# A small transformer on one core: order of the cross attentions' openings, where the first keys of layer 1 are made, and the softmax sums of the last passes

## Chip, cores and metric

One core of one Trainium2 chip runs the whole program in one launch. The metric is device time in microseconds (us), the median of several runs; all times below are us unless marked ns. The core has TensorE (PE, matrix products, with its weight loads as PEld), VectorE (DVE), ScalarE (ACT), GpSimd (POOL) and SyncE (SP, which issues the DMAs here).

## The reference, cut to what matters

Two layers work on 128 latent tokens of width 512. Layer 0 is cross attention, latent attention (MLA) and a mixture of three experts (MoE); layer 1 is cross attention, a state space block (SSM) and a feed forward block. Each starts with a layer norm and adds to `x`.

```python
# layer 0: 32 heads, 4 key/value heads, keys are the 2048 context tokens and the 128 latents (17 tiles of 128)
q = latents @ Wq; k = concat([context, latents]) @ Wk; v = ... @ Wv
attn = softmax(q @ k.T / sqrt(128)); x = x + (attn @ v) @ Wo
# layer 1: 32 heads, 8 key/value heads, keys are the context alone (16 tiles), with biases
q = layernorm(x) @ Wq + bq; k, v = split(ctx @ Wkv + bkv); x = x + softmax(q @ k.T / sqrt(128)) @ v @ Wo + bo
```

## The kernel before

Both cross attentions are one class, `Cross` (from L523). The heads are taken in eight groups of four, so that a tile of scores is 128 keys by 4 x 128 queries (128x512). `attention_plan` (L87) writes the order of all steps as one list, and every engine walks that one list in order (`walk`, L542) and does its own part of each step: so a step late in an engine's queue holds back every later step on that engine. The steps are:

- `WK`, `WV`: weights of a key or value head from the ring of DMA buffers are split in a high and a low part (ACT copies `wk_hi`, `wv_hi` at L743, L751; DVE subtracts `wk_lo`, `wv_lo`, L806). `CTX` n (layer 0) does the same for a block of 512 context tokens (`ctx_act_block` L490, `ctx_dve_block` L500).
- `K` c: keys of a block of 512 tokens on PE, three products for each of 4 chunks (`three_passes`, L474 to L476). `KOUT` evicts them (ACT L768 or L772, DVE). `V` k: values of two tiles, `VOUT` evicts them (ACT L780).
- `QA`, `QB`, `QC`: queries of four heads on PE (L641), `QCOL`, `QHI`, `QLO` scale and split them (DVE, ACT, DVE).
- `S` h, k: scores of a tile, three products, into one of two PSUM banks; it waits for the `MAX` of two tiles before. `KEEP` copies the scores to SBUF (ACT L788), `MAX` keeps the running maximum (DVE L869).
- `TURN`, `NEG`, `ROW`: the maximum over keys, spread over a bank; `SUB` (DVE L888) and `EXP` (ACT L793) make probabilities; `PV` (PE L701) multiplies them with values; `SUM` (POOL L937) adds them up, tile by tile, in `total`.
- After a group `COLS` (PE L710) sums `total` over its partitions: for each of four heads a 128x128 block of `total` is the stationary operand and one column of ones is moved. `INV` inverts, `SPREAD` (PE L716) spreads it, `OUT` scales the heads, `WOA`/`WO` (PE L726) and `XADD` (DVE) project them and add them to `x`.

In pass g the probabilities and `PV` of group g run beside the scores of group g + 1; a pass starts with the queries of the next group. The last pass (g = 7) has no scores beside it. Ahead of pass 0 stands the opening: in layer 0 all keys, all values and the first group's scores, in the order K, two V, four scores at a time, with `CTX` 2 and 3 ahead of two of those fours; in layer 1 keys 0 and 1, values 0, the queries, then four scores, keys and values in turn, while the last three V of eight stand in pass 0. 

Between MoE and the second cross attention stands a layer norm: `ln_dve` (statistics, a power on POOL, `xln`), `ln_pe` (L467, four transposes into bank 7, then a wait for `xlnT`), `ln_act` (L462). Before, `WK` of layer 1 comes behind that norm on every engine. PE waits in order, with weights loaded ahead:

```python
        def ln_pe(pe, n):
            pe.wait_ge(*reach("xln_ready", n + 1))
            for c in range(DC):
                mm = pe.transpose(banks[:, PV_BANK, c * P:(c + 1) * P], xln[:, c * P:(c + 1) * P], ident)
            mm.then_inc(sem("xln_turned"), 1)
            pe.wait_ge(*reach("xlnT_ready", n + 1))
```

Of the kernel before, what the change touches and what calls it, by code (L numbers as in the profile page):

```python
# [82 lines left out]
OUT_BANKS, MAX_BANK, WORK_BANKS = (2, 3), 4, (5, 6, 7)  # L83
DELAY = 2


def attention_plan(layer, tiles, per_kv, per_pair):  # L87
# [9 lines left out]
    def both(pair):  # L97
        return pair[0] + pair[1]

    def first_scores(c):  # L100
        units = [(0, k) for k in range(4 * c, min(4 * c + 4, tiles))]
        return [e for u in units for e in (("S", *u), ("KEEP", *u), ("MAX", *u))]

# [15 lines left out]

    plan, early_values = [], 0  # L120
    if layer == 0:
        plan += [("WK",), ("CTX", 0), ("WV",), ("CTX", 1)]
        for c in range(4):
            plan += both(keys(c)) + both(values(2 * c, -1)) + both(values(2 * c + 1, -1))
            plan += [("CTX", c + 1)] if 1 <= c < 3 else []
            plan += first_queries() if c == 0 else []
            plan += first_scores(c)
        plan += both(keys(4)) + both(values(8, -1)) + first_scores(4)
        early_values = 9
    else:  # L130
        plan += [("WK",), ("WV",)] + both(keys(0)) + both(keys(1)) + both(values(0, -1)) + first_queries()
        for c in range(4):
            plan += first_scores(c)
            plan += both(keys(c + 2)) if c < 2 else [("WK",)] if c == 2 else []
            plan += both(values(c + 1, -1))
        early_values = 5
    plan += boundary(-1, 0, [])

    for g in range(GROUPS):
        h = g + 1  # L140
        ahead = h < GROUPS
# [3 lines left out]
        first_values = list(range(early_values, value_steps)) if g == 0 else []  # L145
        for i in range(tiles + DELAY):
            k = i - DELAY
            scored = ahead and 0 <= k < tiles
            evictions = []
            if i == 1 and ahead:  # L150
                plan += [("QHI", h), ("QLO", h)]
            if i == 2 and new_values:
                plan += [("WV",)]
            if new_keys and i % 4 == 0 and i // 4 < chunks:
                fill, out = keys(i // 4)
                plan += fill
                evictions += out
            if first_values and i % 2 == 0 and first_values[0] <= i // 2 + 2:
                fill, out = values(first_values.pop(0), -1)
# [34 lines left out]
SIGNALS = {  # L194
    "CTX": {},
    "WK": {"wk_hi": 1, "wk_lo": 1},
    "WV": {"wv_hi": 2, "wv_lo": 2},
# [58 lines left out]
def build(nc, a, out):  # L256
# [15 lines left out]
    with ExitStack() as ctx:  # L272
# [190 lines left out]

        def ln_pe(pe, n):
# [3 lines left out]
            mm.then_inc(sem("xln_turned"), 1)  # L468
            pe.wait_ge(*reach("xlnT_ready", n + 1))

# [41 lines left out]
        def flat(ap):  # L512

            return ap.rearrange("p h n -> p (h n)")

        class Cross:
            def __init__(self, layer, before=None):
# [23 lines left out]

            def walk(self, visit):  # L542

                tally = Tally(self.before)
                for e in self.plan:
                    visit(e, tally)
                    for name, by in SIGNALS[e[0]].items():
# [68 lines left out]
            def pe(self, pe):  # L616
# [15 lines left out]
                def visit(e, t):  # L632
                    kind = e[0]
                    if kind in ("QA", "QB", "QC"):
                        if kind == "QA":
# [56 lines left out]
                    elif kind == "PV":  # L692
# [5 lines left out]
                        if tile == 0 and g:  # L698
# [3 lines left out]
                                  scores[:, u % SLOTS, :], start=(tile == 0), stop=(tile == self.tiles - 1)  # L702
                                  ).then_inc(self.sem("pv"), 1)
                    elif kind == "COLS":
                        g = e[1]
                        pe.wait_ge(self.sem("sums"), t.at("sums"))
                        if g:
                            pe.wait_ge(self.sem("held"), t.at("held", 1))
                        for h in range(4):
                            mm = pe.matmul(banks[:, OUT_BANKS[(g + 1) % 2], h:h + 1], total[:, h * P:(h + 1) * P],  # L710
                                           ones[:, 0:1], start=True, stop=True)
                        mm.then_inc(self.sem("e_cols"), 1)
                    elif kind == "SPREAD":
# [17 lines left out]

            def act(self, act):
                def visit(e, t):
                    kind = e[0]
                    bank = banks[:, self.work_bank(t), :]
                    if kind == "CTX":
                        ctx_act_block(act, e[1])
# [62 lines left out]

                self.walk(visit)


            def dve(self, dve):
                def minus(out, in0, hi):
                    return nc.vector.tensor_tensor(out, in0, hi.bitcast(F32), ALU.subtract)  # L806

                def visit(e, t):
                    kind = e[0]
                    bank = banks[:, self.work_bank(t), :]  # L810
                    if kind == "CTX":
                        ctx_dve_block(dve, e[1])
# [12 lines left out]
                    elif kind == "QCOL":  # L825
                        g = e[1]
                        if self.layer == 1 and g == 0:
                            dve.wait_ge(*reach("bo_in", 16))
                            nc.vector.tensor_tensor(x[:], x[:], rows[:], ALU.add).then_inc(sem("bo_added"), 1)
                            dve.wait_ge(*reach("bo_added", 1))  # L830
                        dve.wait_ge(self.sem("q_part"), t.at("q_part"))
                        if self.layer == 0:
# [87 lines left out]

                self.walk(visit)
                dve.wait_ge(self.sem("x_sum"), self.before.get("x_sum", 0) + GROUPS)

# [382 lines left out]
        def moe_act(act):  # L1306
# [20 lines left out]
        def moe_dve(dve):  # L1327
# [645 lines left out]
        def _(pe):  # L1973
# [5 lines left out]
            moe_pe(pe)  # L1979
            ln_pe(pe, 3)  # L1980
            cross[1].pe(pe)
# [6 lines left out]
        def _(act):  # L1988
# [14 lines left out]
        def _(dve):  # L2003
# [10 lines left out]
            dve.wait_ge(*reach("biases_in", 48))  # L2014
            nc.vector.tensor_scalar(bias_q[:], bias_q[:], ATT_SCALE, None, ALU.mult).then_inc(sem("bq_scaled"), 1)
            dve.wait_ge(*reach("bq_scaled", 1))
            cross[1].dve(dve)
            ln_dve(dve, 4)
# [77 lines left out]
```

## Time and profile before

| what | us |
|---|---|
| median of 3 runs | 1327.26 (1326.84 to 1329.18) |
| the profiled execution, its own time | 1326.89 |
| its span in the trace | 1325.1 |
| layer 0: opening, from the first K to the queries of pass 0 | 14.98 to 85.96 |
| layer 0: last pass, from its first PV to the end of the last WO | 409.54 to 447.76 |
| layer 1: from the end of MoE on PE to the first S | 556.36 to 580.70 |
| layer 1: last pass, from its first PV to the end of the last WO | 1017.74 to 1055.73 |

A line of the timeline has its start, its length, engine, line, operation, tiles with shapes, and in brackets the idle time before it and what ended that. The granted clock of PE is given as a share of full speed: 1.00 is 2.4 GHz, 0.50 is 1.2 GHz, and a value between is a stretch that holds both.

### The profile page before, as it was taken

How to read it: one execution, taken by the hardware profiler on the slowest of the kernel's cores; microseconds unless marked ns; L12 is line 12 of the kernel's file. 1: busy time of each engine (PE TensorE's matmuls, PEld its weight loads, DVE VectorE, ACT ScalarE, POOL GpSimd, SP SyncE). 2: the span in 40 equal slices, each digit the busy share in tenths (PEclk: the TensorE clock that was granted, in tenths of full speed). 3: DMA queues.
4: the chain of work that ended last, by engine and by line, in shares of the span. 5: the costliest groups of instructions: out<-in, count | busy, mean ns of one | idle time of the engine just before them, and what ended most of it. 6: DMA issues, size and time to landing. Idle time of an engine off the chain costs nothing.

```text
span 1325.1 us, 17036 instructions
## 1 busy us (share of the span) xinstructions
PE 1223.4 (92%) x5928; PEld 884.2 (67%) x5928; DVE 716.4 (54%) x1325; ACT 615.5 (46%) x1248; POOL 461.0 (35%) x378
## 2 busy tenths in 40 slices
PE   5799999999998797888999999999999688999996
PEld 4676667776663465577778768767775277877872
DVE  3347676346675253234453564465356267777782
ACT  3335554435554144224443343353434147877861
POOL 0015553335555400001423333153334414556560
PEclk9999999999999799999999999999998789999997
DMA  7011022021014336011020210112017077888810
GB/s 252 13 32 41 31 64 88 0 65 56 16 32 138 126 124 228 29 63 40 2 87 9 64 57 32 40 40 81 9 32 262 7 246 241 289 300 302 289 63 8
DMA packets 73232, 129.20 MB, mean 98 GB/s; under 512 B 6696, under 2 KB 17195, under 8 KB 72892
## 3 DMA queue, kind: packets, MB, share of 16 engines
q1 hardware_dynamic: 73148, 128.11, 29.1%
q8 instruction: 49, 0.80, 0.2%
q14 instruction: 35, 0.29, 0.1%
HBM read 127.77 MB, written 0.33 MB: 97 GB/s over the span
## 4 chain that ended last, share of the span: by engine, by line
PE 85%; DVE 6%; ACT 4%; issue 2%; POOL 2%; DMA 0%; POOLq 0%; SPq 0%; DVEq 0%; ACTq 0%
PE banks L701 15%; PE banks L474 12%; PE banks L475 12%; PE banks L476 12%; PE banks L726 5%; PE banks L641 4%; PE banks L1477 4%; PE banks L1537 3%; PE banks L1000 2%; PE banks L1517 2%; POOL total L937 2%; PE banks L690 1%; PE banks L716 1%; ACT scores L793 1%; PE banks L1502 1%
## 5 line engine op out<-in xcount | busy, mean ns | idle before, releaser
L937 POOL TENSOR_TENSOR total<-total,scores 128x512 f32<-128x512 f32 x248 | 321.3, 1295 | 298.3 <-ACT scores L793 286.1
L869 DVE TENSOR_TENSOR top<-top,banks 128x512 f32<-128x512 f32 x248 | 170.3, 686 | 268.3 <-ACT scores L788 266.4
L788 ACT ACTIVATE scores<-banks 128x512 f32<-128x512 f32 x264 | 157.2, 596 | 284.2 <-PE banks L476 283.3
L701 PE MATMUL banks<-scores,values 128*128 128x512 f32 x528 | 266.3, 594 | 1.3 <-ACT scores L793 1.2
L793 ACT ACTIVATE scores<-scores 128x512 f32<-128x512 f32 x264 | 165.2, 629 | 108.3 <-DVE scores L888 107.4
L474 PE MATMUL banks<-q_hi,k_hi 128*128 128x512 f32 x264 | 166.8, 632 | 19.0 <-DVE top L869 10.9
L888 DVE TENSOR_TENSOR scores<-scores,banks 128x512 f32<-128x512 f32 x264 | 177.0, 679 | 5.8 <-PE banks L690 5.1
L701 PEld LDWEIGHTS banks<-scores,values 128*128 128x128 f32 x528 | 99.1, 189 | 40.8 <-issue 11.4
L474 PE MATMUL banks<-wv_hi,ctx_hi 128*128 128x256 f32 x392 | 123.4, 315 | 0.0
L1714 POOL TENSOR_TENSOR gate_lo<-s_w,gate_hi 128x512 fp32r<-128x512 f32 x64 | 93.3, 1488 | 68.0 <-ACT gate_hi L1657 68.0
L476 PE MATMUL banks<-wv_hi,ctx_lo 128*128 128x256 f32 x392 | 110.7, 283 | 0.0
L475 PE MATMUL banks<-wv_lo,ctx_hi 128*128 128x256 f32 x392 | 110.7, 282 | 0.0
L934 POOL COPY total<-scores 128x512 f32<-128x512 f32 x16 | 9.8, 610 | 284.6 <-ACT scores L793 284.6
L475 PE MATMUL banks<-q_lo,k_hi 128*128 128x512 f32 x264 | 104.8, 397 | 0.0
L474 PE MATMUL banks<-ctx_hi,wk_hi 128*128 128x512 f32 (+1 forms) x208 | 96.9, 466 | 8.2 <-DVE ctx_lo L500 6.1
L476 PE MATMUL banks<-q_hi,k_lo 128*128 128x512 f32 x264 | 104.2, 395 | 0.0
L474 PEld LDWEIGHTS banks<-q_hi,k_hi 128*128 128x128 f32 x264 | 50.1, 190 | 71.6 <-issue 45.8
L1477 PE MATMUL banks<-xlnT,s_w 128*128 128x128 f32 x640 | 78.4, 283 | 4.9 <-DVE s_conv L1770 4.9
L475 PE MATMUL banks<-ctx_lo,wk_hi 128*128 128x512 f32 (+1 forms) x208 | 82.3, 396 | 0.0
L476 PE MATMUL banks<-ctx_hi,wk_lo 128*128 128x512 f32 (+1 forms) x208 | 81.7, 393 | 0.0
L474 PEld LDWEIGHTS banks<-wv_hi,ctx_hi 128*128 128x128 f32 x392 | 74.8, 191 | 9.8 <-issue 9.1
L1477 PEld LDWEIGHTS banks<-xlnT,s_w 128*128 128x128 f32 x640 | 76.3, 199 | 6.2 <-issue 6.2
(266 smaller groups left out, 1985.1 us busy)
## 6 DMA issues: line engine op xcount, KB each, us to landing
s_w<-s_in SPq DMA_DIRECT2D x36, 1024.0 KB, 5.3
ring<-Wq SPq DMA_DIRECT2D x64, 256.0 KB, 3.7
ring<-Wo SPq DMA_DIRECT2D x64, 256.0 KB, 3.3
s_w<-s_out SPq DMA_DIRECT2D x16, 1024.0 KB, 5.5
m_wo<-m_wo SPq DMA_DIRECT2D x32, 256.0 KB, 3.0
s_acum<-acum_rows SPq DMA_DIRECT2D x16, 512.0 KB, 6.0
e_w<-e_w SPq DMA_DIRECT2D x6, 1024.0 KB, 8.8
scores<-ctxT SPq DMA_DIRECT2D x4, 1024.0 KB, 11.6
```

Source lines behind the costliest of these rows:

```text
L474: pe.matmul(dst, w_hi, m_hi, start=start and n == 0, stop=False)
L475: pe.matmul(dst, w_hi, m_lo, start=False, stop=False)
L476: mm = pe.matmul(dst, w_lo, m_hi, start=False, stop=stop and n == len(pairs) - 1)
L701: pe.matmul(banks[:, OUT_BANKS[g % 2], :], values[:, tile, kv * P:(kv + 1) * P], scores[:, u % SLOTS, :], start=(tile == 0), stop=(tile == ...
L726: pe.matmul(self.x_bank, heads[:, j, :], w, start=(j == 0), stop=(j == 3)).then_inc(self.sem("wo_part"), 1)
L788: nc.scalar.activation(scores[:, u % SLOTS, :], banks[:, u % SCORE_BANKS, :], ACT.Copy).then_inc(self.sem("s_kept"), 1)
L793: nc.scalar.activation(s, s, ACT.Exp).then_inc(self.sem("exps"), 1)
L869: ins = nc.vector.tensor_tensor(top[:], top[:], s, ALU.max)
L888: nc.vector.tensor_tensor(s, s, banks[:, MAX_BANK, :], ALU.add).then_inc(self.sem("subs"), 1)
L937: ins = nc.gpsimd.tensor_tensor(total[:], total[:], s, ALU.add)
L1477: mm = pe.matmul(banks[:, 3 + m % 2, t * P:(t + 1) * P], w[:, c, t * P:(t + 1) * P], xlnT[:, c, :], start=(c == 0), stop=(c == 3))
L1714: ins = nc.gpsimd.tensor_tensor(gate_lo[:, c, :], s_w[:, n % NSLOT, c, :], gate_hi[:, c, :].bitcast(F32), ALU.subtract)
```

## The change

The openings are written anew: after each one or two scores stands a K or a V. In layer 0 the queries come right behind K 0, then V 0, V 1, `CTX` 2 and K 1, and only then the scores; tiles 13 to 16 stand at the end with nothing between. In layer 1 all eight V are in the opening and none in pass 0. `WK` and `WV` of layer 1 move on ACT and DVE into MoE (`early`), on PE K 0 comes ahead of the norm's transposes (`NORM`), V 0 behind them and ahead of the wait for `xlnT` (`TURNED`); the eviction of K 0 stands on ACT ahead of the copy to `xlnT`. In the last passes POOL sums tiles 0 to 10, and each later tile (six in layer 0, five in layer 1) goes to PE behind its `PV` as `COL`, four products like those of `COLS`, accumulated in the same columns. The loads that wait for the last pass's sums count eleven instead of all.

```diff
+POOL_TILES = 11
+    def opening(between):
+        plan = []
+        for k in range(tiles):
+            plan += [("S", 0, k), ("KEEP", 0, k), ("MAX", 0, k)] + between.get(k, [])
+        return plan
     if layer == 0:
-        plan += [("WK",), ("CTX", 0), ("WV",), ("CTX", 1)]
+        plan = [("WK",), ("CTX", 0), ("WV",), ("CTX", 1)]
+        plan += both(keys(0)) + first_queries()[:4] + both(values(0, -1)) + first_queries()[4:] + both(values(1, -1))
+        between = {}
         for c in range(4):
-            plan += both(keys(c)) + both(values(2 * c, -1)) + both(values(2 * c + 1, -1))
-            plan += [("CTX", c + 1)] if 1 <= c < 3 else []
-            plan += first_queries() if c == 0 else []
-            plan += first_scores(c)
-        plan += both(keys(4)) + both(values(8, -1)) + first_scores(4)
+            between[4 * c - 1] = ([("CTX", c + 2)] if c < 2 else []) + both(keys(c + 1))
+            between[4 * c] = both(values(2 * c + 2, -1))
+            if c < 3:
+                between[4 * c + 1] = both(values(2 * c + 3, -1))
+        plan += between[-1] + opening(between)
     else:
-        plan += [("WK",), ("WV",)] + both(keys(0)) + both(keys(1)) + both(values(0, -1)) + first_queries()
-        for c in range(4):
-            plan += first_scores(c)
-            plan += both(keys(c + 2)) if c < 2 else [("WK",)] if c == 2 else []
-            plan += both(values(c + 1, -1))
-        early_values = 5
+        plan = [("WK",), ("WV",)] + both(keys(0)) + [("NORM",)] + both(values(0, -1)) + [("TURNED",)]
+        plan += first_queries() + both(keys(1))
+        fills = [values(1, -1), keys(2), values(2, -1), keys(3)] + [values(k, -1) for k in range(3, value_steps)]
+        between = {k: both(fill) for k, fill in zip((0, 1, 3, 4, 6, 8, 10, 12, 14), fills)}
+        between[5] = [("WK",)]
+        plan += opening(between)
...
-                plan += [("SUM", g, i - 1), ("PV", g, i - 1)]
+                plan += [("SUM", g, i - 1)] if ahead or i <= POOL_TILES else []
+                plan += [("PV", g, i - 1)]
+                plan += [] if ahead or i <= POOL_TILES else [("COL", g, i - 1)]
...
+        def column_sums(pe, g, rows_of, start, stop):
+            for h in range(4):
+                mm = pe.matmul(banks[:, OUT_BANKS[(g + 1) % 2], h:h + 1], rows_of[:, h * P:(h + 1) * P], ones[:, 0:1],
+                               start=start and h == 0, stop=stop and h == 3)
+            return mm
...
+                    elif kind == "COL":
+                        g, tile = e[1:]
+                        if tile == POOL_TILES:
+                            pe.wait_ge(self.sem("held"), t.at("held"))
+                        column_sums(pe, g, scores[:, self.unit(e) % SLOTS, :], tile == POOL_TILES, False)
...
-            sp.wait_ge(cross[0].sem("sums"), attended["sums"] - cross[0].tiles + 8)
+            sp.wait_ge(cross[0].sem("sums"), attended["sums"] - POOL_TILES + 8)
...
             hidden(0)
+            cross[1].act(act, early=True)
             act.wait_ge(*reach("e_neg_max", 1))
...
+            cross[1].dve(dve, early=True)
             dve.wait_ge(*reach("e_logits", 1))
...
             moe_pe(pe)
-            ln_pe(pe, 3)
             cross[1].pe(pe)
...
             moe_act(act)
-            ln_act(act, 3)
             act.wait_ge(*reach("biases_in", 48))
-            cross[1].act(act)
+            cross[1].act(act, early=False)
```

## Rows read from the trace of the kernel before

**Rows 1.** Waits of PE, whole span: total, times, longest
```profile
PE banks L710 <- POOL total L937: 14.3, 2, 7.4
PE banks L474 <- DVE top L869: 10.9, 6, 4.0
```

**Rows 2.** Timeline, layer 0's opening, PE and DVE
```profile
31.83 0.47 PE L474 MATMUL banks<-q_hi,k_hi 128*128 128x512 f32 x1 [2.26 <-DVE q_lo L806]
...
46.87 2.29 DVE L500 TENSOR_TENSOR ctx_lo<-scores,ctx_hi 128x2048 fp32r<-128x2048 f32 x1 [6.86 <-ACT ctx_hi L490]
```

**Rows 3.** Windows, scores in layer 0's opening: length, busy of each engine, PEclk, DMA
```profile
31.83:85.96 54.13, 44.63 (x255) 38.13 (x256) 17.77 (x22) 18.75 (x29) 0.00 (x0) 0.94 0.04 15
```

**Rows 4.** Timeline of PE, layer 1's opening: starts of K, V, S, S
```profile
584.64 0.40 PE L474 MATMUL banks<-ctx_hi,wk_hi 128*128 128x512 f32 x1
...
587.37 0.28 PE L474 MATMUL banks<-wv_hi,ctx_hi 128*128 128x256 f32 x1
...
590.24 0.40 PE L474 MATMUL banks<-q_hi,k_hi 128*128 128x512 f32 x1
...
590.94 0.40 PE L474 MATMUL banks<-q_hi,k_hi 128*128 128x512 f32 x1
```

**Rows 5.** Ring loads issued from 6.3 to 7.9: issue to landing
```profile
DMA to landing us min/median/max: 10.1/10.2/10.5
```

**Rows 6.** Timeline of PE, end of MoE to layer 1's first scores
```profile
555.24 1.12 PE L1299 MATMUL banks<-e_b,const 1*128 1x512 f32 x2
...
560.20 1.12 PE L467 MATMUL banks<-const,rows 128*128 128x128 f32 x4 [3.84 <-DVE rows L434]
...
580.70 0.47 PE L474 MATMUL banks<-q_hi,k_hi 128*128 128x512 f32 x1 [2.34 <-DVE q_lo L806]
```

**Rows 7.** Chain that ended last: WO within a pass, first queries of layer 1
```profile
287.47 3.64 PE banks L726 x8
...
574.78 3.59 PE banks L641 x32
```

**Rows 8.** Timeline of ACT in MoE
```profile
542.43 0.26 ACT L1322 ACTIVATE e_s<-banks,e_s 128x3 f32<-128x3 f32 x1 [7.67 <-DVE e_s L1346]
```

**Rows 9.** Windows, pass 0 of layer 1, columns as in rows 3
```profile
613.17:665.20 52.03, 50.02 (x242) 37.20 (x241) 25.68 (x40) 23.82 (x42) 20.43 (x16) 1.00 0.08 26
```

**Rows 10.** Timeline, layer 0's last pass, PE and POOL
```profile
404.35 0.95 PE L710 MATMUL banks<-const,total 128*128 128x1 f32 x8
...
416.14 12.28 PE L701 MATMUL banks<-scores,values 128*128 128x512 f32 x28 [0.32 <-ACT scores L793]
416.16 19.62 POOL L937 TENSOR_TENSOR total<-total,scores 128x512 f32<-128x512 f32 x14 [1.96 <-ACT scores L793]
...
435.83 1.87 PE L710 MATMUL banks<-const,total 128*128 128x1 f32 x8 [7.41 <-POOL total L937]
...
438.80 2.04 PE L716 MATMUL banks<-diag_sum,const 128*128 128x512 f32 x2 [1.09 <-DVE diag_sum L897]
...
441.67 6.09 PE L726 MATMUL banks<-ring,heads 128*128 128x512 f32 x8 [0.83 <-DVE heads L906]
```

**Rows 11.** Timeline of PE, layer 1's last pass
```profile
1025.41 11.43 PE L701 MATMUL banks<-scores,values 128*128 128x512 f32 x26 [0.32 <-ACT scores L793]
...
1043.69 1.87 PE L710 MATMUL banks<-const,total 128*128 128x1 f32 x8 [6.85 <-POOL total L937]
```

**Rows 12.** Windows, both sides of layer 0's last pass, columns as in rows 3
```profile
405.00:408.00 3.00, 2.28 (x6) 1.16 (x6) 1.72 (x4) 0.00 (x0) 0.00 (x0) 0.60 0.95 306
...
435.00:438.00 3.00, 1.87 (x8) 1.78 (x8) 0.22 (x2) 0.00 (x0) 3.00 (x3) 0.50 0.76 290
```

**Rows 13.** Window near the end of MLA, columns as in rows 3
```profile
516.00:518.00 2.00, 1.47 (x9) 0.84 (x7) 0.87 (x2) 1.21 (x7) 0.00 (x0) 1.00 1.04 388
```

**Rows 14.** Line L710 alone: duration in ns, least, median, most
```profile
L710 PEld LDWEIGHTS banks<-const,total x128: 190/192/338, 122.8 to 1045.1; 128*128 128x128 f32 x128
L710 PE MATMUL banks<-const,total x128: 169/250/373, 122.9 to 1045.2; 128*128 128x1 f32 x128
```

More of the change, by code:

```diff
@@ L98, in both @@
         return pair[0] + pair[1]
-    def first_scores(c):
-        units = [(0, k) for k in range(4 * c, min(4 * c + 4, tiles))]
-        return [e for u in units for e in (("S", *u), ("KEEP", *u), ("MAX", *u))]
     def first_queries():
@@ L118, in boundary @@
         return o
-    plan, early_values = [], 0
+    def opening(between):
[3 more added lines that the diff above has]
+        return plan
     if layer == 0:
-        plan += [("WK",), ("CTX", 0), ("WV",), ("CTX", 1)]
+        plan = [("WK",), ("CTX", 0), ("WV",), ("CTX", 1)]
+        plan += both(keys(0)) + first_queries()[:4] + both(values(0, -1)) + first_queries()[4:] + both(values(1, -1))
+        between = {}
         for c in range(4):
-            plan += both(keys(c)) + both(values(2 * c, -1)) + both(values(2 * c + 1, -1))
-            plan += [("CTX", c + 1)] if 1 <= c < 3 else []
-            plan += first_queries() if c == 0 else []
-            plan += first_scores(c)
-        plan += both(keys(4)) + both(values(8, -1)) + first_scores(4)
-        early_values = 9
-    else:
-        plan += [("WK",), ("WV",)] + both(keys(0)) + both(keys(1)) + both(values(0, -1)) + first_queries()
-        for c in range(4):
-            plan += first_scores(c)
-            plan += both(keys(c + 2)) if c < 2 else [("WK",)] if c == 2 else []
-            plan += both(values(c + 1, -1))
-        early_values = 5
+            between[4 * c - 1] = ([("CTX", c + 2)] if c < 2 else []) + both(keys(c + 1))
[3 more added lines that the diff above has]
+        plan += between[-1] + opening(between)
+    else:
+        plan = [("WK",), ("WV",)] + both(keys(0)) + [("NORM",)] + both(values(0, -1)) + [("TURNED",)]
[4 more added lines that the diff above has]
+        plan += opening(between)
     plan += boundary(-1, 0, [])
@@ L144, in attention_plan @@
         next_values = list(range(value_steps)) if new_values else []
-        first_values = list(range(early_values, value_steps)) if g == 0 else []
         for i in range(tiles + DELAY):
@@ L155, in attention_plan @@
                 fill, out = keys(i // 4)
[L156 to L159, printed above, removed]
                 plan += fill
@@ L195 @@
     "CTX": {},
+    "NORM": {},
+    "TURNED": {},
+    "COL": {},
     "WK": {"wk_hi": 1, "wk_lo": 1},
@@ L462, in ln_act, with ln_pe_turn @@
             nc.scalar.activation(xlnT[:], banks[:, PV_BANK, :], ACT.Copy).then_inc(sem("xlnT_ready"), 1)
-        def ln_pe(pe, n):
+        def ln_pe_turn(pe, n):
             pe.wait_ge(*reach("xln_ready", n + 1))
@@ L468, in ln_pe @@
             mm.then_inc(sem("xln_turned"), 1)
+        def ln_pe(pe, n):
+            ln_pe_turn(pe, n)
             pe.wait_ge(*reach("xlnT_ready", n + 1))
@@ L540, in totals, with walk @@
                 return last[-1].count
-            def walk(self, visit):
+            def walk(self, visit, early=None):
                 tally = Tally(self.before)
-                for e in self.plan:
-                    visit(e, tally)
+                for n, e in enumerate(self.plan):
+                    if early is None or early == (n < 2):
+                        visit(e, tally)
                     for name, by in SIGNALS[e[0]].items():
@@ L633, in visit @@
                     kind = e[0]
-                    if kind in ("QA", "QB", "QC"):
+                    if kind == "NORM":
+                        ln_pe_turn(pe, 3)
+                    elif kind == "TURNED":
+                        pe.wait_ge(*reach("xlnT_ready", 4))
+                    elif kind in ("QA", "QB", "QC"):
                         if kind == "QA":
@@ L708, in visit @@
                             pe.wait_ge(self.sem("held"), t.at("held", 1))
[L709 to L712, printed above, removed]
+                        column_sums(pe, g, total, g < GROUPS - 1, True).then_inc(self.sem("e_cols"), 1)
                     elif kind == "SPREAD":
@@ L729, in pe, with act @@
                 self.walk(visit)
-            def act(self, act):
+            def act(self, act, early=None):
                 def visit(e, t):
@@ L735, in visit @@
                     bank = banks[:, self.work_bank(t), :]
-                    if kind == "CTX":
+                    if kind == "NORM":
+                        ln_act(act, 3)
+                    elif kind == "CTX":
                         ctx_act_block(act, e[1])
@@ L799, in visit, with dve @@
                                              ).then_inc(self.sem("held"), 1)
-                self.walk(visit)
-            def dve(self, dve):
+                self.walk(visit, early)
+            def dve(self, dve, early=None):
                 def minus(out, in0, hi):
@@ L810, in visit @@
                     bank = banks[:, self.work_bank(t), :]
-                    if kind == "CTX":
+                    if kind == "NORM":
+                        nc.vector.tensor_scalar(bias_q[:], bias_q[:], ATT_SCALE, None, ALU.mult
+                                                ).then_inc(sem("bq_scaled"), 1)
+                    elif kind == "CTX":
                         ctx_dve_block(dve, e[1])
@@ L830, in visit @@
                             dve.wait_ge(*reach("bo_added", 1))
+                            dve.wait_ge(*reach("bq_scaled", 1))
                         dve.wait_ge(self.sem("q_part"), t.at("q_part"))
@@ L919, in visit @@
                         nc.vector.tensor_tensor(x[:], x[:], self.x_bank, ALU.add).then_inc(self.sem("x_sum"), 1)
-                self.walk(visit)
-                dve.wait_ge(self.sem("x_sum"), self.before.get("x_sum", 0) + GROUPS)
+                self.walk(visit, early)
+                if not early:
+                    dve.wait_ge(self.sem("x_sum"), self.before.get("x_sum", 0) + GROUPS)
             def pool(self, pool):
@@ L2014, in _ @@
             dve.wait_ge(*reach("biases_in", 48))
-            nc.vector.tensor_scalar(bias_q[:], bias_q[:], ATT_SCALE, None, ALU.mult).then_inc(sem("bq_scaled"), 1)
-            dve.wait_ge(*reach("bq_scaled", 1))
-            cross[1].dve(dve)
+            cross[1].dve(dve, early=False)
             ln_dve(dve, 4)
```

## The prediction

> **What bounds the kernel now.** I read the waits of PE first, since PE is busy nearly throughout and everything else matters by what it makes PE wait for. Two entries stand out [rows 1]: 14.3 us in only two waits for POOL's running sum, one at the end of each cross attention, and 10.9 us in six waits of a score for the maximum of an earlier tile. Then the timeline of layer 0's opening [rows 2]: the first score waits 2.26 for the split queries, and the two waits of 4.0 come because a context block's copy and its 2.29 subtraction stand in ACT's and DVE's queues ahead of the `KEEP` and `MAX` that free a score bank. The window over the opening's scores [rows 3] has PE busy for 44.63 of 54.13 and a mean granted clock of 0.94. The end of MoE [rows 6] shows PE idle 3.84 for the norm, then for the weights' split, then 2.34 for the queries. Last I read both last passes [rows 10, 11]: `PV` ends, POOL adds on for 7 us, and what comes after runs at half clock [rows 12].
>
> **Units** [rows 4]: a K takes 587.37 - 584.64 = 2.73, a V 2.87, a score tile 0.70, all at the upper clock. The queries of four heads take 3.59 [rows 7].
>
> **Part 1, layer 0's opening.** The work stays; waits go. Now the scores stretch loses 54.13 - 44.63 = 9.50 of waits, and the first score 2.26 ahead of it. A mean clock of 0.94 between the levels 1.2 and 2.4 GHz means 0.06 x 54.13 = 3.25 us of work lost to the lower one. In the new order each pair of scores has a K or V (2.7 to 2.9) in front, more than the 0.7 that a score without one lacks today, and a `CTX` step (2.29 on DVE behind a copy of like length on ACT) has K, score and V, over 6 us, before a bank that it holds up is wanted. `QCOL`, `QHI`, `QLO` run beside V 0, V 1 and K 1. With no long wait I expect no drop of the clock. The queries now start at about 19.9; their loads, issued by 7.9, have landed by 7.9 + 10.2 = 18.1 [rows 5], so they cost nothing. What stays: scores 15 and 16 at the end, with nothing between, one wait of 0.7 (six waits less two of 4.0 leave 2.8 for four [rows 1]). Gain: 9.50 + 2.26 + 3.25 - 0.7 = **14.3**. Bounds: 11.0 if the clock falls as often as now, 15.5 if the slow starts after each wait go too.
>
> **Part 2, MoE to layer 1's first score.** On PE MoE ends at 555.24 + 1.12 = 556.36; the first score starts at 580.70, 24.34 later. New: K 0 2.73 (to 559.1), the wait for `xln` to 560.2 (DVE's norm is unchanged) 1.1, the transposes at the upper clock half of 1.12, 0.6, V 0 2.87, queries 3.59, K 1 2.73: 13.6. V 0 hides the copy to `xlnT`, K 1 (2.73) hides the 2.34 of the query split. Gain: **10.7**. The early `WK` and `WV` are six operations of some 0.65 on ACT and DVE together; ACT there waits 7.67 for DVE [rows 8] and DVE as long for PE's logits, so they cost nothing in MoE; without that cover they would hold up the expert choice by up to 4. The ring loads keep their place on SP's queue, ahead of MoE. The load of `bo` still follows `xlnT`, which is ready at about 561.5 as now, and has till the queries end at 567.4. Bounds: 7.5 to 11.
>
> **Part 3, rest of that opening and pass 0.** Before: 613.17 - 580.70 = 32.47 with V 1 to 4, and pass 0 with V 5 to 7. New: 16 x 0.70 + 2 x 2.73 + 7 x 2.87 = 36.8. Pass 0 has PE busy for 50.02 of 52.03 [rows 9], so three V are worth their 3 x 2.87 = 8.6 there. Gain: 32.47 + 8.6 - 36.8 = **4.3**. Bounds: 1.4 (pass 0 gives back only two thirds, as other engines take over) and 4.7.
>
> **Part 4, last passes.** Layer 0: `PV` ends at 416.14 + 12.28 = 428.42; it runs at 12.28 / 14 = 0.877 a tile and is PE's own pace. POOL takes 1.40 a tile [rows 10]; its eleventh sum, eight tiles after 416.16, ends at 427.4, before PE wants it. A `COL` is the same eight load-and-product instructions as `COLS`: 0.95 at the upper clock, 1.87 at the lower [rows 10]. I take 0.95. PE then ends `PV` and `COL` at 428.42 + 6 x 0.95 = 434.1, `COLS` at 435.1 instead of 437.70: 2.6 gained. `SPREAD` follows 1.09 later as now. If the clock stayed up, it takes half of 2.04, and WO 3.64 [rows 7] instead of 6.09: 1.0 + 2.45 more. Gain **6.0**. Layer 1: `PV` ends at 1036.84, five `COL` and `COLS` lead to 1042.5 instead of 1045.56 [rows 11], 3.0, and the same 3.4 behind: **6.4**. POOL's clearing of MLA's padded weights comes earlier with POOL's end and stays hidden; MLA's output weights, which wait for the last `PV`, start 4.8 later, but their first product is several us after WO. The wait for `held` at the first `COL` is long met.
>
> The Trainium skill (TensorE: Matmul & The Clock Gate, section LDWEIGHTS (loading the stationary operand)) prices a load by the stationary columns alone, about 107 ns for 128; by it a tile's sum is an estimated 0.85, and 13 of them would make the forecast 1.3 better. The trace disagrees on the clock: the same eight take twice as long at the lower one [rows 10], which that rule has no room for.
>
> **Sum.** 14.3 + 10.7 + 4.3 + 6.0 + 6.4 = 41.7. The profiled execution took 1326.89 (span 1325.1), 0.4 under the median of 1327.26; 1326.9 - 41.7 = 1285.2.
>
> **The rivals.**
> 1. *The clock falls before `SPREAD`.* From the last `PV` to `SPREAD` PE does two column sums and then idles, 0.95 + 0.95 + 1.09 = 3.0. Ahead of the last pass a similar stretch (idle, four transposes, `COLS`, idle) ended with the clock down: 0.60 over 405 to 408 [rows 12]. It was some 3.8 long, and both layers show it; 3.0 may do. Price 3.4 a layer: 1288.6 for one, 1292 for both. Chance 0.25.
> 2. *The column sums pull the clock down while they alternate with `PV`.* Then a tile takes 1.75 + 1.87, `COLS` ends at 423.2 + 6 x 3.62 + 1.87 = 446.8, 9.1 later than now, in layer 1 6.8 later, and `SPREAD` and WO stay slow: 29.3 - 15.9 = 13.4 gained, 1313.5. Against it: at the end of MLA PE is busy 1.47 of 2 in small products with waits between, at a clock of 1.00 [rows 13], and `PV` alone is half of the new stretch. Chance 0.08. By the Trainium skill (the same page, section A second HAM failure mode: psum-queue depth-cycling) products broken up by frequent short idles can make the clock swing; the trace shows it fall only after waits of several us.
> 3. *The openings stay bound by ACT and DVE.* If the `CTX` steps still hold back two scores for 4.0 with the clock loss behind them, 8.0 + 3.25 are missing: 1296.5. Against it stands the spare PE work between. Chance 0.07.
> 4. *The sums don't do what they should*: PE's part takes as long as POOL's did, so that the last passes gain nothing, 1297.6. It needs a `COL` of 1.33 (9.28 between 428.42 and 437.70, over seven), half above the row. Chance 0.03.
> 5. *Slower: the eight instructions of a `COL` don't overlap.* In `COLS` loads run beside products. If behind a `PV` each load and its one-column product ran one after the other at the lower clock, a tile would cost 8 x (0.338 + 0.373) = 5.7 [rows 14]; 13 of them are 74 against 9.28 + 8.72 now, 56 lost against 29.3 gained: 1354. It decides at (29.3 + 18.0) / 13 = 3.6 a tile, four times the row. Chance 0.03.
>
> **How the numbers follow.** The forecast has 0.54, its own range from the bounds 1281 to 1291. The predicted time is 1285.2. The range 1279 to 1298 takes in the rivals 1, 3 and 4 and leaves out 2 and 5. A measurement here tells 0.2% (2.7 us) from no change; every case but the fifth is beyond it on the fast side: faster 0.96, same 0.01, slower 0.03.
>
> **What would show it.** Right: no wait of a score over 1 us in either opening; layer 0's opening about 57 long; first score of layer 1 13 to 14 after MoE; pass 0 of layer 1 near 43.4; POOL no longer ahead of `COLS`, `COL` near 0.95 a tile, WO behind it near 3.6 at clock 1.00. Wrong: `COL` over 1.3, a lower clock within the last passes, a wait for `q_lo`, `ctx_lo` or the ring at the new places, or a pass 0 that stays near 52.

## The result and the profile after

The changed kernel takes **1287.53 us** (median of 4 runs, 1287.13 to 1288.17), the kernel before, run beside it, 1328.17 (median of 4, 1326.84 to 1329.18): a ratio of 0.9695, 95% interval 0.9678 to 0.9712. 1285.2 had been forecast. The profiled execution took 1287.14, with a span of 1285.4 against 1325.1, so 39.7 us are to be found in the two traces. Cut at the same steps of the program, they lie here:

| stretch | before | after | saved | forecast |
|---|---|---|---|---|
| start to the first K | 14.98 | 14.81 | 0.2 | 0 |
| layer 0, first K to the end of the opening's last score | 71.15 | 56.25 | 14.9 | 14.3 |
| layer 0, `HOLD` of pass 6 (ACT copies its heads out of PSUM) to the first `PV` of the last pass | 6.62 | 5.67 | 0.95 | 0 |
| layer 0, from there to the end of `COLS` | 28.16 | 25.03 | 3.1 | 2.6 |
| layer 0, end of `COLS` to the end of WO | 10.06 | 9.61 | 0.45 | 3.4 |
| end of MoE on PE to layer 1's first score | 24.34 | 13.54 | 10.8 | 10.7 |
| layer 1, first score to the end of pass 0 | 84.33 | 79.83 | 4.5 | 4.3 |
| layer 1, `COLS` of pass 6 to the first `PV` of the last pass | 5.25 | 4.52 | 0.7 | 0 |
| layer 1, from there to the end of `COLS` | 27.82 | 23.94 | 3.9 | 3.0 |
| layer 1, end of `COLS` to the end of WO | 10.17 | 9.87 | 0.3 | 3.4 |
| all else | | | -0.1 | 0 |

**The waits of PE after** (total, times, longest), to be read against [rows 1]. These are three of the list; POOL's `total` stands nowhere in it any more, and the wait for the maximum has shrunk from 10.9 to 0.7. The two waits for `q_lo` that are left stand in the two passes 0, where they stood before, and not at the new places:

```profile
PE banks L471 <- DVE rows L438: 19.8, 5, 7.6
...
PE banks L481 <- DVE q_lo L829: 2.0, 2, 1.4
...
PE banks L481 <- DVE top L896: 0.7, 1, 0.7
```

**Windows of after** over the scores of layer 0's opening and over pass 0 of layer 1 (length, busy of PE, PEld, DVE, ACT, POOL with counts, granted clock, DMA share, GB/s). The first answers to [rows 3]: PE is busy 37.75 of 38.47 and the clock is 1.00 instead of 0.94. The second answers to [rows 9]: without its three V the pass is 8.6 shorter, counted between the same steps, and PE's idle time stays at 2.0:

```profile
32.59:71.06 38.47, 37.75 (x246) 34.10 (x245) 16.91 (x22) 17.41 (x28) 0.00 (x0) 1.00 0.00 1
587.17:630.39 43.22, 41.21 (x168) 28.28 (x168) 26.29 (x41) 22.54 (x39) 20.39 (x16) 1.00 0.10 31
```

**Timeline of PE after, MoE to layer 1's first score**, against [rows 6]. MoE ends at 536.86 and the first key block stands there. The transposes (L471) wait 0.89 instead of 3.84 and run at the upper clock, 0.66 instead of 1.12; V 0, the queries (3.74) and K 1 follow, and the first score comes without a wait.

```profile
535.74 1.12 PE L1327 MATMUL banks<-e_b,const 1*128 1x512 f32 x2
...
540.70 0.66 PE L471 MATMUL banks<-const,rows 128*128 128x128 f32 x4 [0.89 <-DVE rows L438]
...
544.07 3.74 PE L660 MATMUL banks<-xlnT,ring 128*128 128x128 f32 x32
...
550.40 0.39 PE L481 MATMUL banks<-q_hi,k_hi 128*128 128x512 f32 x1
```

**Timeline of ACT after, in MoE**, against [rows 8]. Behind the early weight split it still waits 6.11 for DVE:

```profile
522.93 0.26 ACT L1351 ACTIVATE e_s<-banks,e_s 128x3 f32<-128x3 f32 x1 [6.11 <-DVE e_s L1376]
```

**Timeline of PE after, layer 0's last pass**, against [rows 10]. L526 is a column sum, `COL` from `scores` and `COLS` from `total`; L720 is `PV`. A `PV` with its `COL` comes every 1.75, of which `PV` is 0.877, so a `COL` costs 0.875 and not the 0.95 of its own row; the rows overlap (`PV` begins at 408.77, before 407.96 + 0.95). Behind the last `PV` stand two column sums side by side, then 1.09 of waiting. After that `SPREAD` (L737) takes 1.37 instead of 2.04, and WO (L747) 6.31, no shorter than the 6.09 before. The last two rows are the same two steps in layer 1:

```profile
407.96 0.95 PE L526 MATMUL banks<-const,scores 128*128 128x1 f32 x8
408.77 1.10 PE L720 MATMUL banks<-scores,values 128*128 128x512 f32 x2
409.71 0.95 PE L526 MATMUL banks<-const,scores 128*128 128x1 f32 x8
...
416.72 0.95 PE L526 MATMUL banks<-const,scores 128*128 128x1 f32 x8
417.53 1.03 PE L526 MATMUL banks<-const,total 128*128 128x1 f32 x8
419.65 1.37 PE L737 MATMUL banks<-diag_sum,const 128*128 128x512 f32 x2 [1.09 <-DVE diag_sum L924]
421.86 6.31 PE L747 MATMUL banks<-ring,heads 128*128 128x512 f32 x8 [0.83 <-DVE heads L933]
...
1007.24 1.86 PE L737 MATMUL banks<-diag_sum,const 128*128 128x512 f32 x2 [1.09 <-DVE diag_sum L924]
1010.45 5.56 PE L747 MATMUL banks<-ring,heads 128*128 128x512 f32 x8 [1.35 <-DVE heads L933]
```

**Windows of after over the same stretch**, columns as above. The clock column is the point: 1.00 through the alternation, and down behind it.

```profile
409.00:412.00 3.00, 3.00 (x18) 2.04 (x17) 0.00 (x0) 0.00 (x0) 2.86 (x3) 1.00 0.93 388
415.00:418.00 3.00, 3.00 (x24) 2.52 (x22) 0.00 (x0) 0.60 (x1) 2.82 (x6) 1.00 0.02 8
...
420.00:423.00 3.00, 2.17 (x4) 0.66 (x3) 0.69 (x1) 0.00 (x0) 0.00 (x0) 0.56 0.89 272
423.00:426.00 3.00, 3.00 (x5) 1.19 (x4) 0.00 (x0) 0.00 (x0) 0.00 (x0) 0.50 1.00 380
```

So the first three parts came in as forecast, and in the fourth the sums ended as early as forecast or earlier, while the clock behind them did not stay up.

### The profile page after: what moved, and what is told of

The parts are those of the page before. It is cut to its first block, busy times and chain, and to the rows that moved or that the text cites. A ratio compares the mean times of both kernels' runs of the same rounds, so it can differ in the third digit from the quotient of the medians.

```text
span 1285.4 us, 17189 instructions
## 1 busy us (share of the span) xinstructions
PE 1218.6 (95%) x6016; PEld 887.7 (69%) x6016; DVE 716.0 (56%) x1325; ACT 616.3 (48%) x1248; POOL 447.2 (35%) x367
## 4 chain that ended last, share of the span: by engine, by line
PE 90%; DVE 5%; ACT 3%; issue 2%; POOL 0%; DMA 0%; POOLq 0%; SPq 0%; DVEq 0%; ACTq 0%
PE banks L720 17%; PE banks L481 12%; PE banks L482 12%; PE banks L483 12%; PE banks L747 5%; PE banks L660 4%; PE banks L1507 4%; PE banks L1567 4%; PE banks L1028 2%; PE banks L1547 2%; PE banks L526 2%; PE banks L709 1%; PE banks L737 1%; PE banks L1532 1%; PE banks L1533 1%
## 5 line engine op out<-in xcount | busy, mean ns | idle before, releaser
L965 POOL TENSOR_TENSOR total<-total,scores 128x512 f32<-128x512 f32 x237 | 307.4, 1297 | 287.7 <-ACT scores L816 276.9
L720 PE MATMUL banks<-scores,values 128*128 128x512 f32 x528 | 268.3, 595 | 1.8 <-ACT scores L816 1.8
L720 PEld LDWEIGHTS banks<-scores,values 128*128 128x128 f32 x528 | 98.5, 189 | 36.5 <-ACT scores L816 9.3
## 6 DMA issues: line engine op xcount, KB each, us to landing
scores<-ctxT SPq DMA_DIRECT2D x4, 1024.0 KB, 10.8
```

Of the source, the lines that this page charges most:

```text
L720: pe.matmul(banks[:, OUT_BANKS[g % 2], :], values[:, tile, kv * P:(kv + 1) * P], scores[:, u % SLOTS, :], start=(tile == 0), stop=(tile == ...
L965: ins = nc.gpsimd.tensor_tensor(total[:], total[:], s, ALU.add)
```

## The experiments

Twelve kernels ran. The first five take the change apart, the sixth sizes a column sum, the last six ask what lowers the clock at the end of the last passes.

### The parts one by one

**The column sums alone**, on the kernel before:

```diff
+POOL_TILES = 11
-                plan += [("SUM", g, i - 1), ("PV", g, i - 1)]
+                plan += [("SUM", g, i - 1)] if ahead or i <= POOL_TILES else []
+                plan += [("PV", g, i - 1)]
+                plan += [] if ahead or i <= POOL_TILES else [("COL", g, i - 1)]
...
```

> The kernel before with the column sums on TensorE alone, both openings and the norm as before. Theory: the sums end 3.1 (layer 0) and 3.5 (layer 1) earlier and nothing else, since the clock falls ahead of SPREAD all the same: 6.6 to 7.5 us faster than before, some 1320.5, COL 0.875 a tile, WO behind it 5.5 to 6.3. Rival: where the clock's fall lies hangs on when the pass comes; at these places it stays up and WO takes 3.6: 12 to 13 us faster, 1315.

Measured: 1322.30 (1320.98 to 1322.98) against 1328.79, a ratio of 0.9952 [0.9935, 0.9969], 6.5 us. The last passes end their column sums 3.1 and 3.5 earlier in its trace; the clock falls behind them as in the changed kernel.

**Layer 0's opening alone**: the changed plan for `layer == 0` on the kernel before, nothing else.

> The kernel before with layer 0's opening alone in the new order. Theory: the opening is bound by waits of PE alone, 14.9 us shorter, 1313; all later stages as long as before. Rival: part of it is given back, because pass 0 starts with its queries' loads not there: 10 us or less.

Measured in a single execution: 1310.03, 3 less than expected; the profiled span is 16.9 under that of before. In its trace the opening accounts for 15.5. The head of layer 0's last pass gives 0.9, though this kernel has no column sums: the clock, 0.60 there before [rows 12], stayed up. So that gain of the changed kernel does not belong to the sums.

**Only the two context blocks moved**, on the kernel before:

```diff
-            plan += both(keys(c)) + both(values(2 * c, -1)) + both(values(2 * c + 1, -1))
-            plan += [("CTX", c + 1)] if 1 <= c < 3 else []
+            plan += both(keys(c)) + ([("CTX", 2), ("CTX", 3)] if c == 0 else [])
+            plan += both(values(2 * c, -1)) + both(values(2 * c + 1, -1))
```

> The kernel before with CTX 2 and 3 moved behind the first keys and nothing else. Theory: the two context blocks in ACT's and DVE's queues are most of layer 0's opening: both waits of 4.0 shrink to 0.7 and the clock doesn't fall behind them, 9.5 to 10 us faster, 1318. Rival: the fours of scores are the cause, wherever CTX stands; or CTX 2 and 3 now delay the queries' split: 6 us or less.

Measured in a single execution: 1319.31, span 1317.5. From the first K to the end of the opening's last score it takes 63.79, 7.4 less than before: neither number was met. The waits of 4.0 are gone, but the window over the scores still has a clock of 0.93, which is 0.07 x 47.21 = 3.3 of work:

```profile
31.34:78.55 47.21, 44.37 (x257) 38.09 (x258) 13.37 (x20) 15.62 (x27) 0.00 (x0) 0.93 0.05 17
```

The low clock lies elsewhere than before. Here it falls at 32.8, with the first two scores behind the wait of 2.26 for the queries, is back at 1.00 before 40, and does not fall again in the opening:

```profile
31.34:36.00 4.66, 3.98 (x12) 2.85 (x13) 1.38 (x2) 1.79 (x3) 0.00 (x0) 0.65 0.47 164
36.00:41.00 5.00, 5.00 (x17) 4.01 (x16) 1.38 (x2) 0.75 (x2) 0.00 (x0) 0.64 0.00 0
```

In the kernel before the same wait of 2.26 left the clock at 1.00, and it fell behind the two waits of 4.0, for instance from 66 to 71:

```profile
31.83:36.00 4.17, 3.44 (x14) 2.37 (x15) 1.57 (x3) 1.82 (x4) 0.00 (x0) 1.00 0.53 185
...
66.00:71.00 5.00, 3.96 (x11) 2.98 (x12) 3.05 (x5) 1.19 (x2) 0.00 (x0) 0.67 0.00 0
```

So `CTX` in front of `KEEP` and `MAX` is half of part 1, and the clock loss is not its consequence alone. The other half goes by its terms to the earlier queries (2.26) and to a K or V ahead of each pair of scores, which take the short waits and the lower clock with them; no run takes these two apart.

**The norm back in front of the first key block**, on the changed kernel, the early weight split kept:

```diff
-        plan = [("WK",), ("WV",)] + both(keys(0)) + [("NORM",)] + both(values(0, -1)) + [("TURNED",)]
+        plan = [("WK",), ("WV",)] + [("NORM",), ("TURNED",)] + both(keys(0)) + both(values(0, -1))
```

> The changed kernel with the first keys of layer 1 put back behind the norm (transposes, then keys 0, values 0), the early split of the weights kept. Theory: PE idles 3.8 for the norm and 0.7 for its transposed copy and the first keys run at the lower clock: first score 19 to 20 after MoE instead of 13.5, so 6 us slower than the changed kernel, 1293.5. Rival: most of the 10.8 came from the weights' early split and the query order: 3 us or less.

Measured in a single execution: 1293.39. From MoE to the first score it takes 19.59 instead of 13.54: 6.05 of part 2's 10.8 are K 0 and V 0 beside the norm, the other 4.75 the early split and K 1 beside the queries' split.

**Layer 1's opening alone**: the changed kernel with layer 0's old opening and all sums on POOL (`POOL_TILES = 17`).

> The kernel before with the change's opening of layer 1 alone (early weight split, first key block ahead of the norm's transposes, keys and values between the scores); layer 0's opening and POOL's sums as before. Theory (parts 2 and 3 stand by themselves: 10.8 + 4.5 by the two traces): 15.3 under the kernel before, 1312.0 to 1313.5. Rival (the parts hang together, for instance part of it is a clock that the other parts keep up): under 13, 1315 or more.

Measured: 1313.52 (1310.51 to 1314.84) against 1327.62, 0.9888 [0.9871, 0.9904]. In the trace the two stretches save 10.80 and 4.46, as in the changed kernel. The profiled execution is nevertheless only 12.1 shorter: layer 0's old opening took 1.1 more, and from the norm's transposes behind layer 1's WO to the end, where nothing was edited, 267.9 instead of 265.0. By the medians the gain is 14.1, between theory and rival. Layer 0's opening (18.8, a single execution), layer 1's (14.1) and the sums (6.5), each alone, add up to 39.4 of the change's 40.6: the parts stand by themselves.

### The size of a column sum

`POOL_TILES = 13` on the changed kernel: two column sums fewer per layer.

> The changed kernel with thirteen tiles on POOL and four (layer 0) and three (layer 1) on TensorE. Theory: a column sum costs PE 0.88 and is hidden by nothing: two fewer in each layer, 3.5 us faster, 1284; POOL's thirteenth sum ends within 0.2 of PE. Rival: POOL is late again: gain under 1.5.

Measured in a single execution: 1284.19, 3.3 under the changed kernel; 4 x 0.875 is 3.5. POOL's total is there 1.6 before PE wants it in layer 0 and some 0.2 late in layer 1.

### What lowers the clock behind the last `PV`

**POOL's total summed earlier**, so that behind the last `PV` only one column sum is left (`COLS` there sums the last tile's scores, `TOTAL` POOL's sum):

```diff
                 plan += [("PV", g, i - 1)]
-                plan += [] if ahead or i <= POOL_TILES else [("COL", g, i - 1)]
+                last = [("COL", g, i - 1) if i < tiles else ("COLS", g)] + ([("TOTAL", g)] if i == tiles - 2 else [])
+                plan += [] if ahead or i <= POOL_TILES else last
...
```

> The changed kernel with the sums of POOL's total moved three tiles ahead of the end, so that one column sum and the 1.09 wait, 2.0, stand between the last PV and SPREAD instead of 3.0. Theory: the clock falls because of that stretch of 3.0; with 2.0 it stays up, SPREAD takes 1.0 and WO 3.6 in both layers: 3 us faster a layer than the changed kernel, 1281.5. Rival: the clock falls because of the alternation of PV and column sums before it, or by chance of its phase: within 1.5 us of 1287.5.

Measured: 1292.71, with a wide spread (1286.86 to 1295.35), not faster than the changed kernel: the theory fell. The timeline of PE in layer 0's last pass (L528 is a column sum, L722 `PV`) and the window over its beginning show why:

```profile
413.34 0.95 PE L528 MATMUL banks<-const,scores 128*128 128x1 f32 x8
414.15 1.03 PE L528 MATMUL banks<-const,total 128*128 128x1 f32 x8
415.04 2.05 PE L722 MATMUL banks<-scores,values 128*128 128x512 f32 x2
416.88 1.71 PE L528 MATMUL banks<-const,scores 128*128 128x1 f32 x8
418.45 2.06 PE L722 MATMUL banks<-scores,values 128*128 128x512 f32 x2
```

```profile
412.00:415.00 3.00, 3.00 (x23) 2.52 (x23) 0.00 (x0) 0.00 (x0) 3.00 (x2) 1.00 0.64 270
415.00:418.00 3.00, 3.00 (x10) 1.97 (x10) 0.00 (x0) 0.00 (x0) 2.82 (x6) 0.51 0.00 0
```

The clock fell at 415, with PE busy all the time, right behind two column sums side by side, and everything after them, to the end of WO, ran at half speed. In layer 1 it fell at 1009.0, 1.6 behind the pair, with a `PV` and a column sum in between.

**Each column sum ahead of its `PV`**, the total still side by side with one of them, and the reciprocal (`INV`) beside the last `PV`. With eleven tiles on POOL the pair stands two `PV` before the end, with twelve ahead of the last (`i == tiles`):

```diff
+                last = ([("TOTAL", g)] if i == tiles - 1 else []) + [("COL", g, i - 1) if i < tiles else ("COLS", g)] + ([("INV", g)] if i == tiles else [])
+                plan += [] if ahead or i <= POOL_TILES else last
                 plan += [("PV", g, i - 1)]
...
```

> The changed kernel with each column sum ahead of its tile's PV, POOL's total ahead of the last two tiles, so that the last PV runs beside the inversion. Theory: the 1.09 wait goes nearly whole and the clock stays up: 4 us a layer, 1279.5. Rival (phase or alternation): only the wait goes, 0.9 a layer, 1285.7.

> As the run with the column sums first, but POOL sums twelve tiles and its total comes right ahead of the last tile. Theory: one column sum less a layer, 0.88 each, POOL's twelfth sum is there in time: 1277.8. Rival: POOL's total is late at that place in layer 1 and PE waits for it 1 us or more: no better than with eleven.

Measured: 1280.36 (1279.64 to 1288.30), 0.9636 [0.962, 0.9653], and with twelve tiles 1280.19 (1277.18 to 1281.32), 0.9635 [0.962, 0.965]. Both have the pair, and in three of their four profiled last passes the clock fell behind it and was back up before WO, which took 3.67. With eleven tiles, layer 0:

```profile
414.00:417.00 3.00, 3.00 (x15) 1.96 (x14) 0.00 (x0) 0.00 (x0) 2.82 (x6) 0.67 0.00 0
417.00:420.00 3.00, 3.00 (x9) 1.97 (x9) 0.87 (x2) 0.00 (x0) 0.58 (x2) 0.50 0.00 0
```

So the median with eleven tiles lies near the theory's 1279.5, but the reason given there, a clock that stays up, does not hold in the profiled execution, which was the slowest of the five (1288.30). Twelve tiles brought 0.2 of the 1.75 that a column sum less in each layer should save, though PE did not wait for POOL. In the fourth last pass, layer 1 with twelve tiles, it stayed up behind the same pair (999.03 and 999.84):

```profile
999.03 0.95 PE L528 MATMUL banks<-const,total 128*128 128x1 f32 x8
999.84 1.03 PE L528 MATMUL banks<-const,scores 128*128 128x1 f32 x8
1000.73 1.10 PE L722 MATMUL banks<-scores,values 128*128 128x512 f32 x2
1001.96 1.10 PE L747 MATMUL banks<-diag_sum,const 128*128 128x512 f32 x2
1004.41 1.96 PE L757 MATMUL banks<-ring,heads 128*128 128x512 f32 x4 [1.35 <-DVE heads L943]
```

**No two column sums side by side.** A new theory came from this: the pair is what lowers the clock. Each of the seven sums (six in layer 1) is put ahead of a `PV` of its own, the total as the last but one:

```diff
+                last = [("COL", g, i) if i < tiles - 1 else ("TOTAL", g) if i < tiles else ("COLS", g)]
+                last += [("INV", g)] if i == tiles else []
+                plan += [] if ahead or i < POOL_TILES else last
                 plan += [("PV", g, i - 1)]
...
```

> The changed kernel with the same seven column sums of each last pass put one ahead of each of the last seven PV, so that no two of them stand side by side; POOL's total is the sixth, and the reciprocal runs beside the last PV. In every trace so far the lower clock came 0 to 2 us behind two column sums with nothing between them, once with a PV right behind them, and never within the alternation. Theory (two neighbouring sums pull the clock down): clock 1.00 to the end of WO in both layers, SPREAD about 1.0 and WO about 3.7; against the changed kernel's 1287.5 this saves the reciprocal's wait (0.9), SPREAD's and WO's half-clock part (1.0 + 2.6 in layer 0, 0.9 + 1.9 in layer 1), some 8 in all: 1279 to 1280. Rival (a run of some 10 us of mixed PV and column sums lowers the clock whatever the order): a lower clock before the last PV, WO partly slow, 1284 to 1290.

Measured: 1281.17 (1280.23 to 1281.43), 0.9645 [0.9631, 0.966]. One premise was too tight: in layer 1 of the runs with thirteen tiles and with the norm in front, the fall had come 2.1 and 2.8 behind the pair. The timeline and windows of layer 0's last pass (L529 a column sum, L723 `PV`, L748 `SPREAD`, L758 WO): the clock is 1.00 throughout, also in layer 1, the wait for the reciprocal is 0.19, `SPREAD` takes 1.10 and WO 3.67.

```profile
414.91 0.95 PE L529 MATMUL banks<-const,total 128*128 128x1 f32 x8
415.72 1.10 PE L723 MATMUL banks<-scores,values 128*128 128x512 f32 x2
416.66 0.95 PE L529 MATMUL banks<-const,scores 128*128 128x1 f32 x8
417.47 1.10 PE L723 MATMUL banks<-scores,values 128*128 128x512 f32 x2
418.76 1.10 PE L748 MATMUL banks<-diag_sum,const 128*128 128x512 f32 x2 [0.19 <-DVE diag_sum L935]
420.69 3.67 PE L758 MATMUL banks<-ring,heads 128*128 128x512 f32 x8 [0.83 <-DVE heads L944]
```

```profile
415.00:418.00 3.00, 3.00 (x21) 2.27 (x19) 0.32 (x2) 0.00 (x0) 2.82 (x6) 1.00 0.00 0
418.00:421.00 3.00, 1.99 (x5) 0.59 (x4) 1.30 (x2) 0.60 (x1) 1.34 (x3) 1.00 0.40 141
421.00:424.00 3.00, 3.00 (x8) 1.33 (x7) 0.00 (x0) 0.00 (x0) 0.00 (x0) 1.00 0.92 285
```

The time is 1.2 over the theory's. In this execution the stretch from the norm's transposes behind layer 1's WO to the end, where nothing was edited, took 266.6 instead of the 265.0 of the changed kernel.

**The same with twelve tiles on POOL** (`POOL_TILES = 12`):

> As the run before, with POOL adding twelve tiles instead of eleven, so that PE does one column sum fewer in each layer (0.875 each). Theory: 1.75 under the run before, 1277.5 to 1278.5, clock 1.00 through WO. It would miss by up to 1 a layer if POOL's twelfth sum ends after PE wants the total. Rival: as before, 1282 to 1288.

Measured: **1279.33** (1278.41 to 1279.83), 0.9632 [0.9618, 0.9646], 1.8 under the run before, as forecast, and so 0.8 over the stated range; clock 1.00 through both ends, one wait of 0.28 for POOL's total in layer 1. It beats both kernels, by 48.6 and 8.2, and spreads over 1.4 where the order before, with twelve tiles, spread over 4.1.

**The same order, but each sum behind its `PV`**, so that one sum and the reciprocal's wait stand behind the last `PV`:

```diff
                 plan += [("PV", g, i - 1)]
+                plan += [] if ahead or i < POOL_TILES else last
...
```

> As the first of these runs, but each column sum behind its PV, so that PE idles 1.09 for the reciprocal ahead of SPREAD as in the changed kernel: one sum and the idle time, no neighbouring sums. Theory (neighbouring sums): the clock stays 1.00, the idle time costs its 0.9 a layer: 1281 to 1282. Rival (the idle time behind a sum is what lowers the clock, as the prediction's first rival has it): SPREAD and WO at half clock as in the changed kernel, 1287 to 1288.

Measured: 1285.66 (1283.99 to 1286.82), 0.9676 [0.966, 0.9693]. The median lies between the two forecasts. In the profiled execution, at 1286.82 one of the two slowest of four, the rival was right: one sum (417.50) and 1.09 of waiting are enough, in both layers.

```profile
416.55 1.10 PE L722 MATMUL banks<-scores,values 128*128 128x512 f32 x2
417.50 0.95 PE L528 MATMUL banks<-const,scores 128*128 128x1 f32 x8
419.54 1.72 PE L747 MATMUL banks<-diag_sum,const 128*128 128x512 f32 x2 [1.09 <-DVE diag_sum L934]
```

```profile
418.00:421.00 3.00, 1.91 (x6) 0.66 (x6) 0.87 (x2) 0.29 (x1) 0.85 (x3) 0.81 0.77 238
421.00:424.00 3.00, 2.17 (x4) 0.92 (x4) 0.69 (x1) 0.00 (x0) 0.00 (x0) 0.50 0.97 277
```

So neither theory holds alone. Ten kernels with column sums give twenty profiled last passes. Sixteen hold two sums side by side, or end in a sum and a wait: the clock fell behind these in fifteen. In the four in which every sum has a `PV` directly behind it, it never fell before the end of WO.

The tally covers the profiled executions alone, one of each kernel. With the total earlier, and with each sum ahead of its `PV` and eleven tiles, that execution was the slowest of its kernel and had the lowest mean clock over the span (0.969 against 0.972 to 0.979, and 0.976 against 0.980 to 0.985), so how often the clock falls there in other executions is not shown. By the medians, keeping the sums apart is not shown to save time either: 1281.17 against 1280.36 with eleven tiles, 1279.33 against 1280.19 with twelve, with intervals that overlap. What the medians show is that the last `PV` behind the last sum, with the reciprocal beside it, takes 6 to 7 us off the changed kernel at the same eleven tiles, in either order; with the sums apart the executions also lie closer together, within 1.2 and 1.4 instead of 8.7 and 4.1.

## Why the prediction came right, point by point

**Part 1** (14.3; measured 14.9) is right by its own steps: the waits went, the clock loss went with them, and one wait of 0.72 remains among the last scores. Its alone-run gave 15.5 for the opening. That the lower clock hung on more than the two `CTX` waits is what moving `CTX` alone showed.

**Part 2** (10.7; measured 10.8) is right, and its cover held: the early split stands in ACT's idle time in MoE, where ACT after it still waits 6.1 for DVE. Putting the norm back first cost 6.05, the two products that it had been said to cover.

**Part 3** (4.3; measured 4.5) is right; pass 0 gave back the three V in full, 51.86 to 43.22, and no other engine took over.

**Part 4** (6.0 + 6.4; measured 3.6 + 4.2 from the first `PV` to the end of WO) is where a term was mis-sized: "If the clock stayed up, it takes half of 2.04, and WO 3.64 instead of 6.09: 1.0 + 2.45 more." The clock did not stay up: the prediction's own sign of being wrong, a lower clock within the last passes, showed in both layers. Of the 3.4 per layer 0.45 and 0.3 came. Rival 1, given 0.25, is what happened, in both layers and at about its price (2.95 and 3.1). It would have meant 1292; that the time is nearer to the forecast than to that comes from terms the sum did not have: a `COL` of 0.875 instead of 0.95 (about 0.5 a layer), the heads of both last passes at a better clock (0.95, and 1.1 with layer 1's first products), and 0.6 more in part 1. So the total is partly right by offsetting errors of some 6 and 4 us.

The argument against rival 2, that the clock falls "only after waits of several us", was too simple. The fall of [rows 12] already stood behind two idle times of 1.50 and 0.72 with transposes and a column sum between them:

```profile
403.89 0.63 PE L684 MATMUL banks<-const,top 128*128 128x128 f32 x4 [1.50 <-DVE top L869]
...
406.02 2.08 PE L690 MATMUL banks<-diag,const 128*128 128x512 f32 x2 [0.72 <-DVE diag L880]
```

The alternation itself did keep the clock up, as argued, but the earlier-total kernel lost it with PE fully busy. Rivals 3, 4 and 5 are out: openings without long waits, 6.5 us for the sums alone, 0.875 for a `COL`.

## What to carry to other kernels

Work for an idle slot is worth what the waits and the lower clock in that slot cost, so order the plan such that each wait of PE has an independent product in front of it, and count the clock as part of the price. When small products are put among large ones, put a large one last and start the other engines' step (here the reciprocal) from the small one before it: the same products cost 1285.7 with the sum last and 1281.2 with `PV` last. Alternating them one to one kept the profiled clock up and the executions close together, but brought no clear gain in the median. A stretch taken out of the critical path is only fully gained if what follows runs at the clock it had been costed at.

## What was not expected of the hardware

The granted clock fell while PE was busy 3.00 of 3.00, behind two column sums side by side. The Trainium skill (TensorE: Matmul & The Clock Gate, section What's actually happening) has the gate follow how busy PE has been; in that window of the profile the busy share alone does not tell the fall from the alternation that kept 1.00, with the same 3.00.

The fall is not the same in every execution of a program part: the head of layer 0's last pass, the same code in all kernels, had a clock of 0.60 before [rows 12], 1.00 after; and the earlier-total kernel spread over 8.5 us. Why one of the sixteen kept its clock stays open, as do the 1.6 to 3.0 us that the stretch from the norm's transposes behind layer 1's WO to the end takes longer in three of the fourteen profiled executions. The wait of 2.26 for layer 0's first queries lowered the clock in the run with `CTX` moved and left it at 1.00 in the kernel before; that too is open.
